# A vision tower in one kernel: new slots and in-slot orders for its stages, and pixels and six tiles loaded ahead of the other weights

### Which function is being tuned?

```python
h = tok(x)                     # 16x16 patches: 196 tokens of 256 per image, W (256, 768) and a bias
h = layernorm(h + mamba(h))    # in_proj, conv of 4 taps, silu, x_proj -> dt, B, C; state scan (512 ch x 16 states)
                               #   y = sum_n scan * C + D * x; layernorm(y) * silu(z); out_proj
h = layernorm(h + ffn(h))      # sigmoid(Wr xr) * (Wv relu(Wk xk)^2), xr and xk mixed with the token before
h = layernorm(h + attn(h))     # 8 heads, leaky-relu scores, softmax
h = layernorm(h + moe(h))      # softmax gate, the best 2 of 8 experts, all 8 computed
```

### What does the change do?

The slots of about 40 stages move, most by one, a few by more, and on every engine the order of the stages inside a slot is a new one. No instruction of the steady part is added or taken away. At the start, SyncE issues the pixels of the first image first and then 26 weight loads; ScalarE issues the other six loads (`head`) at the same time from its own queue. TensorE, ScalarE and VectorE begin when these six have landed; the wait for the other weights and their preparation on VectorE move to the first image's tanh (ScalarE), gate (VectorE) and x projection (TensorE).

```diff
-AT_LOAD = -46
-AT_PATCH = (-30, -28, -26,)
+AT_LOAD = -54
+AT_PATCH = (-30, -29, -26,)
-AT_EMBED = -25
+AT_EMBED = -24
 AT_EMBED_OUT = -24
 AT_XB = -23
-AT_XPROJ = -15
-AT_XPROJ_OUT = -14
-AT_PROJ_STORE = -27
-AT_DT_LOAD = -21
+AT_XPROJ = -16
+AT_XPROJ_OUT = -15
+AT_PROJ_STORE = -30
+AT_DT_LOAD = -29
-AT_B = (-19, -19, -18, -18,)
-AT_C = (-16, -17, -7, -13,)
+AT_B = (-24, -25, -16, -17,)
+AT_C = (-18, -21, -11, -14,)
...
-AT_H1T_OUT = 31
-AT_MIX = 31
+AT_H1T_OUT = 29
+AT_MIX = 32
...
-AT_ATT_STD = 59
-AT_ATT_NORM = 61
+AT_ATT_STD = 60
+AT_ATT_NORM = 65
 AT_H3T = 66
...
-        loads = [(wtok, w_tok), (btok, b_tok), (win, w_in), (cw, conv_w), (cb, conv_b), (wxp, w_xproj),
+        head = [(idn, ident), (wtok, w_tok), (btok, b_tok), (cw, conv_w), (cb, conv_b), (win, w_in)]
+        loads = [(wxp, w_xproj),
...
+            def load_rest():
+                for dst, src in loads:
+                    sp.dma_start(dst[:], src).then_inc(w_landed, 16)
...
                     for s, q in at(AT_LOAD):
                         load(s)
-
-            for dst, src in loads:
-                sp.dma_start(dst[:], src).then_inc(w_landed, 16)
+                        if s == 0:
+                            load_rest()
...
             def xproj(s):
+                if s == 0:
+                    pe.wait_ge(w_landed, W_ALL)
+                    pe.wait_ge(const_ready, CONSTS)
...
-            pe.wait_ge(w_landed, W_ALL)
-            pe.wait_ge(const_ready, CONSTS)
+            pe.wait_ge(head_landed, W_HEAD)
...
             def tanh_of_x(s):
                 act.wait_ge(conv_step, (TAPS - 1) * IC * (s + 1))
+                if s == 0:
+                    late_weights()
                 go(S.tile, xbs[:].rearrange("p (a b) t -> p a (b t)", a=2), ACT.Tanh).then_inc(tanh_x, 1)
+
+            def late_weights():
+                act.wait_ge(w_landed, W_ALL)
+                go(negA[:], negA[:], ACT.Exp).then_inc(nega_exp, 1)
+                act.wait_ge(zeros_ready, ZEROS)
+                act.wait_ge(const_ready, CONSTS)
...
-            act.wait_ge(w_landed, W_ALL)
-            go(negA[:], negA[:], ACT.Exp).then_inc(nega_exp, 1)
-            act.wait_ge(zeros_ready, 4)
-            act.wait_ge(const_ready, CONSTS)
+            for dst, src in head:
+                act.dma_start(dst[:], src).then_inc(head_landed, 16)
+            act.wait_ge(head_landed, W_HEAD)
+            act.wait_ge(conv_ready, CONV)
...
             def gate_x(s):
+                if s == 0:
+                    constants()
...
-            dve.wait_ge(w_landed, W_ALL)
-            for t in (cw, cb, lng, lnb, wv):
-                v.tensor_scalar(t[:], t[:], 0.5, None, ALU.mult).then_inc(const_ready, 1)
...
+            dve.wait_ge(head_landed, W_HEAD)
+            for t in (cw, cb):
+                v.tensor_scalar(t[:], t[:], 0.5, None, ALU.mult).then_inc(conv_ready, 1)
+            dve.wait_ge(conv_ready, CONV)
```

More of the change, by code:

```diff
@@ L73 @@
 AT_XD = -15
-AT_XPROJ = -15
-AT_XPROJ_OUT = -14
-AT_PROJ_STORE = -27
-AT_DT_LOAD = -21
+AT_XPROJ = -16
+AT_XPROJ_OUT = -15
+AT_PROJ_STORE = -30
+AT_DT_LOAD = -29
 AT_SOFT = -13
-AT_U = -14
+AT_U = -13
 AT_IN = -3
@@ L98 @@
 AT_OUT_STATS = 27
-AT_OUT_STD = 26
+AT_OUT_STD = 27
 AT_OUT_NORM = 28
 AT_H1T = 31
-AT_H1T_OUT = 31
-AT_MIX = 31
+AT_H1T_OUT = 29
+AT_MIX = 32
 AT_RK = 32
@@ L109 @@
 AT_FFN_T = 40
-AT_FFN_STATS = 39
-AT_FFN_STD = 39
-AT_FFN_NORM = 43
+AT_FFN_STATS = 40
+AT_FFN_STD = 40
+AT_FFN_NORM = 42
 AT_H2T = 43
@@ L116 @@
 AT_QK_OUT = 44
-AT_VALUES = 47
-AT_VALUES_OUT = 49
+AT_VALUES = 49
+AT_VALUES_OUT = 50
 AT_SCORES = (45, 46, 47, 50,)
-AT_TURN_P = (49, 51, 54, 56,)
-AT_AV = (51, 53, 56, 58,)
+AT_TURN_P = (48, 51, 54, 56,)
+AT_AV = (51, 52, 56, 57,)
 AT_PR = (44, 45, 47, 51,)
-AT_MAX = (46, 47, 48, 52,)
+AT_MAX = (46, 48, 51, 52,)
 AT_PROBS = (46, 48, 53, 55,)
-AT_PT = (50, 51, 53, 56,)
-AT_AV_OUT = (53, 59,)
-AT_TURN_AV = (54, 61,)
+AT_PT = (49, 51, 53, 56,)
+AT_AV_OUT = (52, 58,)
+AT_TURN_AV = (53, 61,)
 AT_MEET = (55, 60,)
 AT_ATT = 60
-AT_ATT_STD = 59
-AT_ATT_NORM = 61
+AT_ATT_STD = 60
+AT_ATT_NORM = 65
 AT_H3T = 66
@@ L136 @@
 AT_GATE_EXP = 69
-AT_TOP2 = 70
+AT_TOP2 = 69
 AT_WS = 71
[L139 to L142, removed]
+AT_WS_OUT = 70
+AT_GATE_STORE = 54
+AT_GATE_LOAD = 54
+AT_H3T2 = 76
 AT_SCALE = (75, 76, 77, 78,)
@@ L145 @@
 AT_ACC_OUT = 80
-AT_MOE_T = 82
-AT_MOE_STATS = 82
-AT_MOE_STD = 82
+AT_MOE_T = 81
+AT_MOE_STATS = 81
+AT_MOE_STD = 81
 AT_MOE_NORM = 83
@@ L325, in vit_tower @@
         x_landed = sem("x_landed")
+        head_landed = sem("head_landed")
         w_landed = sem("w_landed")
         out_landed = sem("out_landed")
+        conv_ready = sem("conv_ready")
         const_ready = sem("const_ready")
@@ L379, in vit_tower @@
                  (bk, b_k), (wvv, w_vv), (bv, b_v), (gam, gamma), (wg, w_g), (bg, b_g), (we, w_e), (be, b_e),
-                 (idn, ident), (qmask, q_mask), (kmask, k_mask), (rk, rank_of)]
+                 (qmask, q_mask), (kmask, k_mask), (rk, rank_of)]
+        W_HEAD = 16 * len(head)
         W_ALL = 16 * len(loads)
-        CONSTS = 14
+        CONV = 2
+        ZEROS = 4
+        CONSTS = 12
         def schedule(eng, step):
@@ L437, in at @@
                         return live(b, par, g, slot)
+                    for s, q in at(AT_GATE_STORE):
+                        store_gates(s)
+                    for s, q in at(AT_PROJ_STORE):
+                        store_proj(s)
+                    for ng in range(GC):
+                        n0 = NG * ng
+                        for s, q in at(AT_B[ng]):
+                            after(sp, xs_pool, WIDES * s - WC + ng // 2 + 1)
+                            spread_rows(s, Bb[:, n0:n0 + NG, :], 1 + n0, NG, B_landed[ng])
                     for s, q in at(AT_DT_LOAD):
@@ L446, in step @@
                             spread_rows(s, Cb[:, n0:n0 + NG, :], 1 + STATES + n0, NG, C_landed[ng])
-                    for s, q in at(AT_PROJ_STORE):
-                        store_proj(s)
                     for s, q in at(AT_STORE):
                         store_out(s)
[L451 to L457, removed]
                     for s, q in at(AT_GATE_LOAD):
@@ L514, in at @@
                         return live(b, par, g, slot)
+                    for s, q in at(AT_U):
+                        make_u(s, q)
+                    for s, q in at(AT_OUT_STD):
+                        inverse_std(s, "out")
+                    for s, q in at(AT_Y_STD):
+                        inverse_std(s, "y")
+                    for s, q in at(AT_MOE_STD):
+                        inverse_std(s, "moe")
+                    for s, q in at(AT_FFN_STD):
+                        inverse_std(s, "ffn")
                     for k in range(WIDES):
@@ L518, in step @@
                             inputs(s, q, k)
-                    for s, q in at(AT_MOE_STD):
-                        inverse_std(s, "moe")
                     for s, q in at(AT_ATT_STD):
@@ L525, in step @@
                             times_c(s, k)
[L526 to L533, removed]
             nc.gpsimd.memset(h1T[:, :, 0:1], 0.0).then_inc(zeros_ready, 1)
@@ L538, in _ @@
             nc.gpsimd.memset(mone[:], -1.0).then_inc(zeros_ready, 1)
-            pool.wait_ge(zeros_ready, 4)
+            pool.wait_ge(zeros_ready, ZEROS)
             schedule(pool, step)
@@ L755, in at @@
                         return live(b, par, g, slot)
+                    for s, q in at(AT_H3T2):
+                        turn(s, "h3T2", h3)
+                    for s, q in at(AT_V):
+                        pe.wait_ge(ksq_ready, s + 1)
+                        channel_major(s, "v", wv, ka)
+                    for s, q in at(AT_QK):
+                        queries_keys(s)
+                    for s, q in at(AT_TURN_Y):
+                        turn_y(s)
+                    for s, q in at(AT_OUT):
+                        project_out(s)
@@ new lines, in step @@
+                    for s, q in at(AT_Z):
+                        project_in(s, hT[q], "z", IC)
+                    for s, q in at(AT_WARM[1]):
+                        keep_busy(WARM[1])
+                    for s, q in at(AT_FFN_T):
+                        pe.wait_ge(where["v"].drained, where["v"].count("v", s))
+                        turn_back(s, "ffnT", rs)
+                    for s, q in at(AT_WS):
+                        turn_gates(s)
+                    for s, q in at(AT_XB):
+                        pe.wait_ge(where["embed"].drained, where["embed"].count("embed", s))
+                        project_in(s, hT[q], "xb", 0)
@@ new lines, in step @@
+                    for s, q in at(AT_H1T):
+                        pe.wait_ge(where["outT"].drained, where["outT"].count("outT", s))
+                        turn(s, "h1T", h1)
+                    for p in range(PAIRS):
+                        for s, q in at(AT_PAIR[p]):
+                            expert_pair(s, p)
+                    for s, q in at(AT_MOE_T):
```

(177 more changed lines are left out.)

19 lines of the change are left out of this document (removed).

### Where does the old version spend its time?

How to read it: one execution, slowest core, us unless ns; L and a number is a source line. 1 busy time by engine, 2 the same in 40 slices (tenths; PEclk the granted TensorE clock), 3 DMA queues, 4 the chain that set the end, 5 groups by cost and what they waited for, 6 DMA issues and landing times.

```text
span 4498.6 us, 92573 instructions
## 1 busy us (share of the span) xinstructions
PE 4150.4 (92%) x32128; PEld 3625.2 (81%) x32128; DVE 3749.3 (83%) x7246; ACT 3836.7 (85%) x10114; POOL 4031.8 (90%) x2120
## 2 busy tenths in 40 slices
PE   4689999999999999999999999999999999999986
PEld 3678888888888888888888888888888888888775
DVE  2678889888888888888988988888888888898853
ACT  3688988988988998898898898898899889889852
POOL 3999999999999999999999999999999999999930
PEclk8799999999999999999999999999999999999987
DMA  4332332233233233233233223323323323323200
GB/s 100 71 71 65 75 82 75 67 82 78 69 78 80 70 77 87 67 76 82 69 73 82 75 67 82 78 70 77 80 69 76 89 66 76 82 68 74 70 19 29
DMA packets 730609, 328.75 MB, mean 73 GB/s; under 512 B 631542, under 2 KB 655392, under 8 KB 729888
## 3 DMA queue, kind: packets, MB, share of 16 engines
q1 hardware_dynamic: 730144, 322.83, 29.1%
HBM read 307.82 MB, written 14.90 MB: 72 GB/s over the span
## 4 chain that ended last, share of the span: by engine, by line
PE 65%; ACT 19%; DVE 5%; POOL 5%; issue 3%; DMA 1%; SPq 1%; DVEq 0%; POOLq 0%; ACTq 0%
PE G L738 15%; PE YB L608 13%; PE G L575 6%; ACT dA L915 5%; PE SB L679 4%; PE G L660 4%; PE SB L584 4%; PE G L628 4%; PE G L652 3%; POOL X L497 2%; ACT pr L987 2%; PE SB L689 2%; POOL X L486 2%; DVE xbs L1110 2%; PE G L636 2%
## 5 line engine op out<-in xcount | busy, mean ns | idle before, releaser
L1145 DVE TENSOR_TENSOR_SCAN X<-dA,X 128x392 f32<-128x392 f32 x2048 | 1870.5, 955 | 142.0 <-ACT dA L915 96.7
L497 POOL TENSOR_TENSOR X<-X,Cb 128x1568 f32<-128x1568 f32 x512 | 1802.8, 3521 | 129.7 <-DVE X L1145 127.2
L486 POOL TENSOR_TENSOR X<-u,Bb 128x1568 f32<-128x1568 f32 x512 | 1804.2, 3524 | 0.1
L915 ACT ACTIVATE dA<-dt,negA 128x195 f32<-128x195 f32 x4096 | 1510.5, 414 | 64.6 <-DVE X L1145 46.0
L608 PE MATMUL YB<-idn,X 128*98 128x128 f32 x8192 | 1086.3, 276 | 23.6 <-POOL X L497 23.6
L608 PEld LDWEIGHTS YB<-idn,X 128*98 128x98 f32 x8192 | 908.2, 129 | 155.8 <-issue 102.1
L738 PE MATMUL G<-hg,we 128*128 128x196 f32 x4096 | 711.2, 332 | 8.3 <-DVE hg L1256 6.1
L738 PEld LDWEIGHTS G<-hg,we 128*128 128x128 f32 x4096 | 684.8, 192 | 10.8 <-issue 7.5
L987 ACT ACTIVATE pr<-pr,nmx 98x196 f32<-98x196 f32 x1024 | 453.4, 446 | 9.1 <-DVE nmx L1192 9.1
L584 PE MATMUL SB<-hT,win 128*128 128x196 f32 x2048 | 368.2, 333 | 14.5 <-ACT pT L998 5.6
L584 PEld LDWEIGHTS SB<-hT,win 128*128 128x128 f32 x2048 | 335.5, 190 | 29.5 <-issue 21.3
(11 more groups left out here) (151 smaller groups left out, 6554.7 us busy)
## 6 DMA issues: line engine op xcount, KB each, us to landing
Bb<-proj_rows SPq DMA_DIRECT2D x256, 392.0 KB, 4.2
Cb<-proj_rows SPq DMA_DIRECT2D x256, 392.0 KB, 3.8
Gb<-gate_rows SPq DMA_DIRECT2D x64, 784.0 KB, 4.1
px<-in_x SPq DMA_DIRECT2D x1024, 36.8 KB
out<-ob SPq DMA_DIRECT2D x64, 196.0 KB
dtin<-proj_rows SPq DMA_DIRECT2D x64, 98.0 KB, 3.0
we<-in_w_e SPq DMA_DIRECT2D x1, 2048.0 KB
proj_rows<-pj SPq DMA_DIRECT2D x64, 25.3 KB
```

What stands on the lines that cost most here:

```text
L486: tt(X[(WIDES * s + w) % RING][:], u[q % 2][:, c:c + 1, :].broadcast_to([P, NW, T]), Bb[:, n0:n0 + NW, :], ALU.mult).then_inc(xs_pool, 1)
L497: tt(t[:], t[:], Cb[:, n0:n0 + NW, :], ALU.mult).then_inc(prod_ready, 1)
L915: last = go(dA[i % DRING][:, j, 1:T], dt_[q % 2][:, c, 1:T], ACT.Exp, scale=negA[:, c, n:n + 1])
L1145: v.tensor_tensor_scan(t, dA[i % DRING].rearrange("p n t -> p (n t)"), t, 0.0, ALU.mult, ALU.add).then_inc(scan_done, 1)
```

### How fast was the old version?

| | |
|---|---|
| median of 3 runs | 4496.96 us (4495.98 to 4497.75) |
| profiled execution, its span | 4498.6 us, 92573 instructions |
| TensorE matmul busy | 4150.4 us, 92% |
| TensorE weight load busy (beside the matmuls) | 3625.2 us, 81% |
| GpSimd busy | 4031.8 us, 90% |
| ScalarE busy | 3836.7 us, 85% |
| VectorE busy | 3749.3 us, 83% |
| chain that ended last, by engine | TensorE 65%, ScalarE 19%, VectorE 5%, GpSimd 5%, issue 3% |

### What did the forecast say?

The prediction took the steady part to be bound by TensorE, with GpSimd close behind. From 4497 us it took 12 us for the start and 25 us for the layout, giving 4460 us, range 4415 to 4500 us.

### Faster or slower?

Run time stayed within half a per cent, down by 0.42%.

The changed kernel took 4479.53 us (median of 4 runs, 4475.54 to 4482.20) against 4497.35 us before (median of 4 runs, 4495.98 to 4498.76): 17.8 us less, a ratio of 0.9958 with a 95% interval of 0.9944 to 0.9972.

A forecast was written before the change was run, and what follows sets the result against it.

The forecast's parts named there:

- the start: Filling of the pipeline: pixels issued before the other weights take 12 us off the path, once.
- the layout: Steady part: ScalarE's gain reaches the end only where TensorE waits for it, 0.4 us of 66.6 per image, 25 us in all.
- the pixels, issued first: Start: the first matmul waits until 30.81 us for pixels that need 13.7 us; issued first, they land near 15 us.
- the first tanh: Start, ScalarE: it now waits for the other weights and their preparation, and starts near 37 instead of 48.87 us.
- The preparation: Start: preparing the other weights after they land takes 2 us before the first tanh.
- the landing of the late weights: Start: the other weights, issued from about 13 to 26 us, land some 7 us after the last issue, at 33 to 35 us.
- ScalarE's wait of 2.9 us for the attention norm: Steady part: ScalarE waits 2.9 us per image for the norm's shift; moving the norm four slots later should remove most.
- bound by TensorE: Steady part: TensorE works 63.7 of 66.6 us per image, so a layout can take at most 2.9 us, some 180 us in all.
- a stall of ScalarE at the embedding's drain: Steady part: ScalarE stalls in the embedding matmuls' slot; decays and scan slip 0.5 us per image, about 4517 us; slower overall 0.17.

### Why was the prediction right in its direction and where its sum was wrong?

The kernel became 17.8 us faster, 4497.35 to 4479.53 us (ratio 0.9958, 0.9944 to 0.9972). The main cause is the start: pixels and six tiles loaded ahead of the other weights. With this new loading order alone, on the old slots, the kernel took 4485.6 us against 4498.3 us, 12.7 us less (0.9970, 0.9960 to 0.9981); with the new slots and orders alone, on the old start, it took 4492.4 us, 5.9 us less (0.9987, 0.9978 to 0.9996). The forecast was 12 us for the start and 25 us for the layout (the new slots and orders), 4460 us in all, with a range of 4415 to 4500 us.

**The start.** The forecast said that the pixels, issued first, would land near 15 us, that the other weights would hold up the first tanh, and that the tanh would start near 37 us. The first matmul started at 16.55 us for 30.81 us, the tanh at 38.34 us for 48.87 us, the first scan at 69.02 us for 78.50 us. So 14.3 us at the first matmul became 10.5 us at the tanh and 9.5 us at the first scan. Of the difference the load of ScalarE's function table took 1.3 us: before, ScalarE did it while it waited for the weights, now it stands between the first transposes and their copies. The slower embeddings of the first two images took 0.7 and 1.6 us: the first image's 24 matmuls lasted 7.15 us for 6.17 us (0.3 us of that came back, as its copies took less), the second's 7.25 us for 5.69 us. They were slower because more of them ran at the lower level of TensorE's clock: in the second image's, the granted clock rose from 0.50 to 1.00 after 3.0 us before the change and after 6.2 us with it. Preparing the late weights on VectorE took 1.8 us, and 0.5 us came back at the softplus.

The preparation was in the forecast, at 2 us, and so was the landing of the late weights, at 33 to 35 us: the last that the trace has of them is at 33.8 us. But it was not what held the tanh: the exponential of the decay weights, which needs all of them, ended its wait at 36.57 us with the convolution's last tap. That the tanh came within 1.3 us of the forecast is therefore in part luck, and the 12 us, meant for the path that fills the pipeline, were 9.5 us at the first scan. The 12.7 us of the new loading order alone have an interval of 8.5 to 18 us, so they fit both.

**The steady part.** The step that failed is the layout's term. The forecast took 0.4 us of 66.6 us per image, because ScalarE's wait of 2.9 us for the attention norm would go and TensorE would wait less for ScalarE; measured were 0.12 us, a period from one image to the next of 66.43 us for 66.55 us (0.15 us on the mean of 48 images), and in all 5.9 us for 25 us. The wait did go. With this one slot moved and nothing else, the kernel took 4499.3 us (1.0004, 0.9995 to 1.0013) at the old period, and ScalarE waited 3.5 us per image for VectorE in other places. The longest wait of an engine was given a price in the period, as if it stood on the path that sets it; it stood where the engine was ahead.

**What bounds it.** The forecast called the steady part bound by TensorE, with 2.9 us of idle time as the limit. Taking 0.99 us of matmuls per image from TensorE lowered the period by 0.10 us, 2.56 us of table loads from ScalarE by 0.09 us, both together by 0.20 us, and 1.67 us of GpSimd's products by nothing. So none of these three engines sets the period by its work alone; VectorE's work was not made less in any run. With the 0.99 us of matmuls gone, the chain of waits left TensorE at one place, from the drain of y to the scores, and went over ScalarE's queries and keys, 4.78 us in place of 5.19 us: there, two ways of almost equal length run side by side. That what is taken away is worth only the distance to the next way is argued from this one piece and not shown: it became 0.41 us shorter and the period 0.10 us. "Perfetto Trace Analysis" in the Trainium skill, section "Identifying the Most-Contended Engine", says to optimize the engine with the highest occupancy first (TensorE judged by its weight loads or by the share of its peak rate that it reaches). By the busy times that is GpSimd, 948 of 1000 us here against 838 us of weight loads, and making its work less by 1.67 us per image gave nothing: this case goes against the rule.

**The other side.** The forecast feared a stall of ScalarE at the embedding's drain, 0.5 us per image. No such wait is among ScalarE's waits in the steady part of the changed kernel.

**Open.** Which of the 40 moves of slots and orders give the 0.12 us, and which waits hold the last 66.23 us, the runs don't tell. Slots and orders were not taken apart: no kernel with the new slots and the old orders was run.

### What carries over to other kernels?

A gain in a start counts where the first stage of the steady work begins, not where the first load lands; count what else was hidden in the wait that goes (here a table load, and weights to be prepared). In this software pipeline, with four engines busy for 88 to 96% of a period, ScalarE's longest wait was worth nothing, and work taken from an engine was worth a tenth of itself or less: before a wait is given a price, change the one slot or take the work away, and read the period between the same instruction of two images, which shows 0.1 us in one profile.

### What did the runs show of the hardware that had not been expected?

The pixels of the first image, 16 transfers of 36.8 KB, took 13.87 us to issue on SyncE and the first matmul that needs them started 1.9 us after the last issue: nearly all of the time to that matmul passed while they were being issued. The next two batches of 16 took 11.47 and 11.93 us; what sets this pace the runs don't tell. ScalarE's six loads with 1.9 MB were issued from 0.73 to 3.84 us and the last had landed at 11.21 us beside them.

The trace's clock entries begin at 26.4 us in the changed kernel and at 37.7 us in the kernel before; a stretch ahead of the first entry is shown with 1.00. The 24 matmuls of the second image's embedding began at the lower level of 1.2 GHz, after 6.0 us in which TensorE waited for the copies of the pixels, and ended at the upper one of 2.4 GHz. Busy time on both sides of the rise, as stretch, its length, busy us and instructions of TensorE's matmuls, its weight loads, VectorE, ScalarE and GpSimd, then granted clock and DMA; first of the changed kernel's first and second image, then of the second image before:

```profile
20.47:26.43 5.96, 5.96 (x18) 5.96 (x19) 0.00 (x0) 0.00 (x0) 0.00 (x0) 1.00 0.98 251
26.43:27.62 1.19, 1.19 (x7) 0.89 (x6) 0.00 (x0) 0.00 (x0) 0.00 (x0) 1.00 0.64 234
50.99:57.15 6.16, 6.16 (x19) 6.16 (x20) 0.00 (x0) 0.00 (x0) 4.46 (x2) 0.50 0.59 57
57.16:58.24 1.08, 1.08 (x7) 0.78 (x5) 0.00 (x0) 0.00 (x0) 0.00 (x0) 1.00 0.59 61
```

```profile
62.03:65.03 3.00, 3.00 (x9) 3.00 (x10) 0.00 (x0) 0.00 (x0) 2.92 (x2) 0.50 1.06 390
65.03:67.72 2.69, 2.69 (x16) 2.40 (x15) 0.00 (x0) 0.00 (x0) 2.69 (x2) 1.00 0.57 63
```

At 0.50 a matmul came every 0.33 us, at 1.00 every 0.17 us, so that all 24 would take about 8 us at the lower level (an estimate from these rows); at the upper one, in the steady part, they take about 4.2 us. The first row is shown with 1.00, but it lies ahead of the first entry, and its matmuls came every 0.33 us too: TensorE ran there at the lower level.

A switch of ScalarE's table costs 1.28 us in this trace, with the next activation 0.02 us behind it and the one ahead ending 0.01 us before. "ScalarE: Activation LUTs" in the Trainium skill, section "What ACT_TABLE_LOAD costs", gives about 1283 ns for the load, which agrees, and about 1380 ns for a drain on top, which does not show in these rows:

```profile
2055.94 0.38 ACT L942 ACTIVATE ysb<-YB 98x256 f32<-98x256 f32 x1
2056.33 1.28 ACT L923 ACT_TABLE_LOAD   x1
2057.63 1.88 ACT L923 ACTIVATE dt<-dtin,dtb,dtw 128x196 f32<-128x196 f32 x4
```
